# Last stage: the network leads by two steps, TensorE waits once per producer, node rows load behind the first turn, and VectorE shares both LayerNorms' last scalings

### What does this kernel compute?

```python
x = _layernorm(x + _L0_gnn_ref(x, edge_index, edge_attr_128, ...), axis=-1)
x = _layernorm(x + _L1_gnn_ref(x, edge_attr_3, edge_weight, src, dst, 50000, ...), axis=-1)

# the second layer, which is the last stage of the kernel
h = jax.nn.silu(emb @ mlp_w0 + mlp_b0)           # hidden0: 8 -> 64, per edge
h = jax.nn.silu(h @ mlp_w1 + mlp_b1)             # hidden1: 64 -> 64
w = (h @ mlp_w2 + mlp_b2).reshape(-1, 4, MUL)    # path weights: 64 -> 128
xs = s @ W_up0 / MUL ** 0.5                      # "up", here after the gather
xv = jnp.einsum('nmc,mk->nkc', v, W_up1) / MUL ** 0.5
ss = xs[senders]                                 # the gather of node rows
vv = xv[senders]
m0 = w[:, 0] * ss
m1 = w[:, 1][:, :, None] * ss[:, :, None] * Y1[:, None, :]
m2 = w[:, 2][:, :, None] * vv
m3 = w[:, 3] * (jnp.einsum('emc,ec->em', vv, Y1) / SQ3)
msg_s = jax.ops.segment_sum(jnp.concatenate([m0, m3], axis=1), receivers, ...)
msg_v = jax.ops.segment_sum(jnp.concatenate([m1, m2], axis=1), receivers, ...)
out_s = msg_s @ W_out0 / (2 * MUL) ** 0.5        # here before the sum
out_v = jnp.einsum('nmc,mk->nkc', msg_v, W_out1) / (2 * MUL) ** 0.5
```

### What does the change do?

- The hidden network leads by two steps in place of four (`LEAD = 2`); the stage has 61 steps in place of 63, and the lags of the node chunks shrink by four with it.
- TensorE drops waits that another of its waits already covers: one wait per producer is left before a group of products.
- The wait for the second part of the rounded weights moves from the front of TensorE's program to the first path weights.
- SyncE loads the node rows `x3s` only once the first turn has ended.
- In both LayerNorms, and in the paths that are not taken here, VectorE scales tiles 1 to 3 of each of the last eight chunks and ScalarE only tile 0; the store waits for both.

```diff
@@ -39,6 +39,7 @@
 BEHIND = 5
 ROWS = 100
 AHEAD = 4
+LAST = 8
 BN_EPS = 1e-5
 LN_EPS = 1e-5
 NO_ROW = 1 << 24
...
@@ -1238,7 +1240,8 @@
                 run(dve, NC, (lag + 4, lambda n, b: self.offset(dve, n, b)), *stages,
                     (lag + 1, lambda n, b: self.halves(dve, n, b)), (lag + 3, lambda n, b: self.invert(dve, n, b)),
                     (lag, lambda n, b: self.moments(dve, n, b)), (lag + 1, lambda n, b: self.square(dve, n, b)),
-                    (lag + 2, lambda n, b: self.variance(dve, n, b)), peeled=rounds)
+                    (lag + 2, lambda n, b: self.variance(dve, n, b)),
+                    (lag + 8, lambda n, b: self.scale_last(dve, n, b)), peeled=rounds)
 
             def moments(self, dve, n, b):
                 dve.wait_ge(self.u_ready, n * S + b + 1)
@@ -1295,11 +1298,27 @@
                                              in1=self.var[h][:, :], op0=ALU.mult, op1=ALU.mult)\
                         .then_inc(self.f_ready, 1)
 
+            def last(self, n, b):
+
+                return isinstance(n, int) and n * S + b >= NC - LAST
+
+            def scale_last(self, dve, n, b):
+
+                if self.last(n, b):
+                    h = b // QD
+                    dve.wait_ge(self.f_ready, n * QS + h + 1)
+                    wait_reuse(dve, self.o_store[h], n * 32)
+                    for j in range(1, TC):
+                        g = b % QD * TC + j
+                        ins = dve.tensor_scalar(self.o[h][:, b % QD, j, :], self.u[b][:, j, :],
+                                                self.var[h][:, g:g + 1], self.nb[h][:, g:g + 1], ALU.mult, ALU.add)
+                    ins.then_inc(self.l_ready, 1)
+
             def scale(self, act, n, b):
                 h = b // QD
                 act.wait_ge(self.f_ready, n * QS + h + 1)
                 wait_reuse(act, self.o_store[h], n * 32)
-                for j in range(TC):
+                for j in range(1 if self.last(n, b) else TC):
                     g = b % QD * TC + j
                     ins = act.activation(self.o[h][:, b % QD, j, :], self.u[b][:, j, :], ACT.Identity,
                                          bias=self.nb[h][:, g:g + 1], scale=self.var[h][:, g:g + 1])
@@ -1308,6 +1327,8 @@
             def store(self, eng, n, b):
                 if b % QD == QD - 1:
                     eng.wait_ge(self.o_ready, n * S + b + 1)
+                    if self.last(n, b):
+                        eng.wait_ge(self.l_ready, n * S + b + 1 - (NC - LAST))
                     for lo, hi in split_rows():
                         if self.out_wide is not None:
                             eng.dma_start(self.out_wide[bass.ds(n * QS + b // QD, 1), lo:hi, :]
@@ -1454,7 +1475,8 @@
             o_ready, a_done = sem("one_hot1_ready"), sem("messages1_added")
             m_store = [sem(f"messages1_stored{h}") for h in range(RP)]
             norm = Norm("norm1", sb, sem, out_tiles, None, LN_EPS)
-            STEPS = EC + 13
+            LEAD = 2
+            STEPS = EC + LEAD + 9
 
             def chunk_at(a, lag):
 
@@ -1485,6 +1507,7 @@
                             for h in range(RP):
                                 sp.wait_ge(m_store[h], 32 * uses(EPAIRS, h, RP))
                             return
+                        sp.wait_ge(t_done, 1)
                         for c in range(0, NC, QD):
                             load_quad(sp, xs, x1_tiles, x_load, norm.u_ready, c // S, c % S)
 
@@ -1494,8 +1517,10 @@
                 def _(pe):
                     def hidden0(i, k):
 
-                        wait_reuse(pe, r_h2, i)
-                        wait_reuse(pe, t_copied, k + 1)
+                        if k >= 0:
+                            pe.wait_ge(t_copied, k + 1)
+                        else:
+                            wait_reuse(pe, r_h2, i)
                         for v in range(TC):
                             mm = pe.matmul(p_xt[:, v * R:(v + 1) * R], w_mlp0[:, v, :], emb_t[:, i, :],
                                            start=True, stop=True)
@@ -1503,26 +1528,35 @@
 
                     def hidden1(i, k):
 
-                        pe.wait_ge(r_h1, i + 1)
-                        wait_reuse(pe, t_copied, k + 1)
+                        if k >= 0:
+                            pe.wait_ge(t_copied, k + 1)
+                        else:
+                            pe.wait_ge(r_h1, i + 1)
                         pe.matmul(p_xt[:, 0:CN], w_mlp1[:, :], h1[i % 2][:, :], start=True, stop=True)\
                             .then_inc(r_m1, 1)
 
                     def turn(k):
 
                         pe.wait_ge(g_done[k % ES], (k // ES + 1) * (16 * TC))
-                        wait_reuse(pe, t_copied, k)
-                        done = min(k + 4, EC)
-                        pe.wait_ge(r_h1, (done + 1) // 2)
-                        pe.wait_ge(r_h2, done // 2)
+                        done = k + LEAD
+                        if done > EC:
+                            pe.wait_ge(t_copied, k)
+                        elif done % 2:
+                            pe.wait_ge(r_h1, (done + 1) // 2)
+                        else:
+                            pe.wait_ge(r_h2, done // 2)
                         for j in range(TC):
                             mm = pe.transpose(p_xt[:, j * R:(j + 1) * R], xg[k % ES][:, j, :], ident[0:R, 0:R])
                         mm.then_inc(t_done, 1)
 
                     def path_weights(k):
                         i = k // 2
-                        pe.wait_ge(hl_ready, i + 1)
-                        wait_reuse(pe, w_copied, k)
+                        if k == 0:
+                            pe.wait_ge(wl_ready, 1)
+                        if k % 2 == 0:
+                            pe.wait_ge(hl_ready, i + 1)
+                        if k + LEAD >= EC:
+                            pe.wait_ge(w_copied, k)
                         for q in range(2):
                             for n, (w, v) in enumerate(((wm_hi, h2_hi), (wm_hi, h2_lo), (wm_lo, h2_hi))):
                                 mm = pe.matmul(p_w[q][:, 0:CN], w[:, k % 2, q, :], v[i % EP][:, :],
@@ -1530,14 +1564,13 @@
                         mm.then_inc(w_done, 1)
 
                     def up(k):
-                        pe.wait_ge(t_copied, k + 1)
-                        wait_reuse(pe, m_ready, k)
+                        if k + LEAD >= EC:
+                            pe.wait_ge(t_copied, k + 1)
                         pe.matmul(p_up[:, 0:CN], w_up[:, :], xt[k % 2][:, :], start=True, stop=True)\
                             .then_inc(u_done, 1)
 
                     def outputs(k):
                         pe.wait_ge(m_ready, k + 1)
-                        wait_reuse(pe, c3, k)
                         for q, w in ((0, w_outA), (1, w_outB)):
                             for j in range(TC):
                                 mm = pe.matmul(p_o[q][0:R, j * D:(j + 1) * D], m[k % 2][q][:, j * R:(j + 1) * R],
@@ -1551,10 +1584,12 @@
                             max_val=RING - 1,
                             skip_runtime_bounds_check_because="a place in the ring, made on the chip from compares")
                         chunks = min(c // 2 + 2 + c % 2, EC)
-                        pe.wait_ge(o_ready, c + 1)
-                        pe.wait_ge(c3, chunks)
-                        pe.wait_ge(mirrored, (chunks - 1) // RC + 1)
-                        wait_reuse(pe, norm.u_ready, c - 1)
+                        if c >= 2:
+                            pe.wait_ge(norm.u_ready, c - 1)
+                        else:
+                            pe.wait_ge(c3, chunks)
+                            pe.wait_ge(mirrored, 1)
+                            pe.wait_ge(o_ready, c + 1)
                         for j in range(TC):
                             for k in range(2):
                                 mm = pe.matmul(p_agg[c % 2][0:R, j * D:(j + 1) * D], hot[c % HOTS][:, 2 * j + k, :],
@@ -1563,9 +1598,8 @@
                         mm.then_inc(a_done, 1)
 
                     def program(slow):
-                        pe.wait_ge(wl_ready, 1)
                         for a in range(STEPS):
-                            k = a - 4
+                            k = a - LEAD
                             if 0 <= k < EC:
                                 turn(k)
                             if 0 <= k - 1 < EC:
...
@@ -1611,8 +1645,8 @@
 
                     def program(slow):
                         for a in range(STEPS):
-                            k = a - 4
-                            scaled = [] if slow else chunk_at(a, 26)
+                            k = a - LEAD
+                            scaled = [] if slow else chunk_at(a, 22)
                             if 0 <= k < EC:
                                 turned(k)
                             if a < EC:
...
@@ -1701,6 +1735,8 @@
 
                     def nodes(c):
 
+                        if 0 <= c - 9 < NC:
```

(16 more changed lines are left out.)

### What did one profiled run look like?

The page is one execution under the profiler, slowest core; times in us unless marked ns, Lnnn a source line. Parts: engine busy times, 40 slices in busy tenths (PEclk is TensorE's granted clock), DMA queues, the critical chain, the costliest instruction groups (busy, mean ns, idle before and its releaser), DMA issues. The chain is left out here.

```text
span 1463.3 us, 27431 instructions
## 1 busy us (share of the span) xinstructions
PE 1173.9 (80%) x7693; PEld 1031.7 (71%) x7693; DVE 1172.2 (80%) x2556; ACT 858.3 (59%) x1707; POOL 781.9 (53%) x643
## 2 busy tenths in 40 slices
PE   3699899999699999994544444079999999999981
PEld 1699799999577777773433333058888888888871
DVE  4567977776499999995867667149999999999992
ACT  0222322222478888883567777433677777777755
POOL 5888888881245555551333333288866566566000
PEclk9999999999799999997656665579999999999996
DMA  3999999993344444424999998463566666666433
GB/s 87 178 203 248 234 217 235 227 241 106 112 127 133 141 133 140 140 98 125 275 303 305 301 301 278 123 98 66 124 145 141 142 142 142 142 142 142 117 98 100
DMA packets 266570, 247.09 MB, mean 169 GB/s; under 512 B 38082, under 2 KB 254194, under 8 KB 260194
## 3 DMA queue, kind: packets, MB, share of 16 engines
q1 hardware_dynamic: 166835, 147.86, 42.5%
q0 software_dynamic: 36000, 51.67, 14.2%
q10 hardware_dynamic: 63609, 46.01, 10.4%
HBM read 155.43 MB, written 89.60 MB: 167 GB/s over the span
## 5 line engine op out<-in xcount | busy, mean ns | idle before, releaser
L1469 POOL DMA_INDIRECT x1g<-x_after_layer,src_all x200 | 277.0, 1385 | 145.5 <-PE p_xt L1519 84.4
L1304 ACT ACTIVATE norm_o<-norm_u,norm_nb,norm_var 125x128 f32<-125x128 f32 x800 | 321.1, 481 | 13.9 <-DVE norm_nb L1294 10.5
L223 POOL DMA_INDIRECT xg<-in_x_dram,src_all x200 | 258.6, 1293 | 71.6 <-issue 70.1
L1560 PEld LDWEIGHTS p_agg<-message_ring,hot 125*125 125x125 f32 x1600 | 188.6, 190 | 36.5 <-issue 33.4
L1398 PE MATMUL p_r<-ident,r 128*125 128x128 f32 x400 | 93.6, 424 | 146.3 <-POOL r L1372 132.5
L921 PE MATMUL p_agg<-message_ring,hot 125*125 x1600 | 192.9, 274 | 17.3 <-DVE hot L858 17.3
L1560 PE MATMUL p_agg<-message_ring,hot 125*125 x1600 | 195.2, 278 | 8.5 <-DVE norm_u L1698 8.5
L921 PEld LDWEIGHTS p_agg<-message_ring,hot 125*125 125x125 f32 x1600 | 184.2, 189 | 17.6 <-issue 17.6
L1398 PEld LDWEIGHTS p_r<-ident,r 128*125 128x125 f32 x400 | 87.2, 306 | 152.9 <-issue 89.8
L1246 DVE BATCH_NORM_STATS2 norm_st<-norm_u 125x6 f32<-125x128 f32 x800 | 173.1, 279 | 4.4
L1095 POOL TENSOR_TENSOR zt_rest<-zt_in,zt_rounded 128x500 fp32r<-128x500 f32 x75 | 120.5, 1607 | 85.7 <-ACT zt_rounded L1136 85.7
(11 more groups left out here) (206 smaller groups left out, 2419.6 us busy)
## 6 DMA issues: line engine op xcount, KB each, us to landing
xs<-in_x_dram SPq DMA_DIRECT2D x25, 896.0 KB
x2s<-in_x_dram SPq DMA_DIRECT2D x25, 896.0 KB
x_after_layer<-norm_o POOLq DMA_DIRECT2D x25, 896.0 KB, 9.8
x3s<-x_after_layer SPq DMA_DIRECT2D x25, 896.0 KB
out_dram<-norm_o ACTq DMA_DIRECT2D x25, 896.0 KB
z_transposed<-zt SPq DMA_DIRECT2D x75, 250.0 KB, 7.3
zt_in<-z_transposed SPq DMA_DIRECT2D x75, 250.0 KB
z_transposed<-y ACTq DMA_DIRECT2D x75, 250.0 KB, 2.3
```

What stands on the lines that cost most here:

```text
L223: pool.indirect_dma_start(out=xg[k % ES][:, j, :], out_offset=None, in_=x, in_offset=bass.IndirectOffsetOnAxis(ap=src_all[:, k * TC + j:k ...
L1304: ins = act.activation(self.o[h][:, b % QD, j, :], self.u[b][:, j, :], ACT.Identity, bias=self.nb[h][:, g:g + 1], scale=self.var[h][:, g:g ...
L1469: pool.indirect_dma_start(out=xg[k % ES][:, j, :], out_offset=None, in_=x1_dram, in_offset=bass.IndirectOffsetOnAxis(ap=src_all[:, k * TC ...
L1560: mm = pe.matmul(p_agg[c % 2][0:R, j * D:(j + 1) * D], hot[c % HOTS][:, 2 * j + k, :], ring[:, k:k + RING, :][:, bass.ds(at[j], 1), :] .re ...
```

### What were the times without the change?

| | |
|---|---|
| time, median of 3 runs | 1457.06 us (1448.08 to 1462.11) |
| time of the profiled execution | 1464.93 us |
| its span | 1463.3 us |
| TensorE busy | 1173.9 us (80%) |
| VectorE busy | 1172.2 us (80%) |
| ScalarE busy | 858.3 us (59%) |
| GpSimd busy | 781.9 us (53%) |

### Faster or slower?

New time over old: 0.9886, so faster.

The changed kernel takes 1441.15 us (median of 4 runs, 1436.37 to 1443.43) where the kernel before takes 1458.4 us (4 runs, 1448.08 to 1462.11). The ratio is 0.9886 with a 95% interval from 0.9849 to 0.9923: about 17 us, or 1.1%, faster.

What follows compares the result with a forecast made beforehand. The prediction took VectorE to set the pace through most of the last stage, so only three ends counted: 6 + 3.5 + 8.5 = 18 us, giving 1439 us, with a range from 1428 to 1452.

Steps and rivals of the forecast that it cites:

- First LayerNorm's end: End of the first LayerNorm: VectorE takes 18 of the last 24 scalings, the root is no longer queued; 6 us off.
- Start: Last stage's start: first turn no longer awaits the network's second pair, up to 5.7 us; 3.5 us taken, loads competing.
- Very end: End of the last stage: VectorE's 4.22 us wait goes and it scales 12 of the last 16 tiles; 8.5 us off.
- Middle: Between the last stage's ends: VectorE sets the pace, so TensorE's fewer waits are worth next to nothing; zero counted.
- The rival, a slower kernel: Shorter lead: 25 pairs stop TensorE for two 0.68 us subtractions, 34 us back, 1473 us; slower by over 1%: chance 0.08.

### Why the prediction held, and where its terms were off

The main cause of the gain is that VectorE shares the last scalings of both LayerNorms. With the sharing alone put into the kernel before, it took 1443.88 us against 1457.64; with it alone taken out of the changed kernel, that took 1457.66. In the traces it shortens the first LayerNorm's end from 14.52 to 9.35 us and the very end from 17.75 to 9.06, 13.9 of the 16.0 us that the changed kernel gains behind the first LayerNorm's last node sum. The forecast of 1439 us by three ends, and nothing in between, named the places rightly; its terms missed by these sizes.

- **First LayerNorm's end, forecast 6 us, measured 5.17.** VectorE was to take 18 of the last 24 tiles, and ScalarE's root of the variance to come sooner. The term was a little too large. ScalarE's price of 0.39 us per tile was read from a row and held. VectorE's was estimated at 0.22 us from statistics over the same tile, and a scaling takes 0.26: 15 in 3.94 us, 12 in 3.17. Besides, VectorE's first three scalings stand 0.77 us ahead of the variance that the root waits for; the forecast took the root as freed without looking at what the new work stands ahead of.
- **Start, forecast 3.5 us, measured 3.73.** The size came out by luck, for the step behind it was incomplete. The forecast took the first turn, TensorE's transposes of the first gathered rows, as held alone by the hidden network of the second pair of edge chunks, worth up to 5.7 us, and counted the later loading of node rows only as a cost. But the trace of the kernel before has those rows landing in the 2.36 us ahead of that turn, so that the shorter lead alone could win 2.4 us at most. With the lead of two and the loads put back to the start of the stage, the first node sum came 51.41 us behind the first gather, as before (51.36), and the rows of the first turn weren't there for 13.7 us; TensorE also stood for 7.33 us in that run, for no reason that the profile names. With the later loads and the lead of four the first node sum came after 50.70 us, and only with both after 47.63. In the changed kernel the first turn came 6.63 us earlier, 1.00 of it because TensorE's first product stood 3.65 us behind the first gather and not 4.65: it no longer waits for the rounded weights, which were themselves ready 0.62 us sooner. Then 2.9 us were lost again, in place of the 2.2 in the forecast: the second turn waited 2.93 us for its gathered rows, which came beside the loads.
- **Very end, forecast 8.5 us, measured 8.69.** VectorE's 12 tiles take 3.17 us and not 2.6, but ScalarE, which issues a store for 1.61 us first, ends its four 0.2 us behind them, so the miss cost nothing.
- **Middle, forecast zero, measured 1.07 us lost.** VectorE is busy for 99% of it in either kernel, and from chunk 40 to chunk 80 the node sums take 183.70 us before and 183.69 in the changed kernel. The forecast that fewer waits on TensorE are worth nothing under a full VectorE held. What was lost lies in two places: 1.25 us behind a store whose issue held ScalarE for 3.89 us and with it TensorE and VectorE, and 0.59 us where one more subtraction falls into the middle; the kernel before loses 0.75 us elsewhere.
- **The rival, a slower kernel, did not come.** With the shorter lead each of the 25 pairs was to stop TensorE for two lengths of VectorE's 0.68 us subtraction, which would have made 1473 us. In the middle that subtraction ends 1.79 us before the products that read it begin, and TensorE has no wait for it anywhere in the trace.

The price of ScalarE's scaling can also be had from the Trainium skill, "ScalarE: Activation LUTs", section "What ACT_TABLE_LOAD costs": there an instruction with a bias per partition takes about 280 ns and 0.833 ns per element, a further operand per partition about 93 ns, and instructions in a row overlap by about 93 ns. For 128 elements with bias and scale that makes an estimate of 480 ns for one and 387 ns in a row. The trace agrees: 481 ns is the mean of one, and 24 in 9.32 us are 388 ns each.

### What carries over to other kernels?

Where a stage is bound by one engine nearly all the time, look at its first and last microseconds. Here the engine that bounds it had nothing to do there, and the end waited for a serial run of small instructions on another one. Sharing that run paid 13.9 us; fewer waits on an engine that isn't the bound bought no step any time. Where two things hold the same instruction, as the network's second pair and the late gathered rows did here, a change that removes one of them pays little: either alone gave at most 0.7 us of the start, both together 3.7. And before spans of two profiles are compared, cut them at marks in the program: here 12.6 of 28.6 us of the difference lay ahead of the change.

### What did the runs show of the hardware that was not expected?

With the node rows loaded from the start of the stage, TensorE stood for 7.33 us in front of a product whose operands were ready, while the DMA engines' share, which adds up their queues, was 1.19; with the loads behind the first turn the same product waited 0.95 us for its Silu. The profile names no releaser. A candidate is the fetch of instructions: by the Trainium skill, "Runtime: NRT & Kernel Launch", section "Instruction fetch mechanics", a branch to code that isn't at hand makes the engine wait for a DMA that brings it. The last stage is entered by a branch, and DMA traffic of instructions is in the trace, but no run here shows that this is what TensorE waited for; the kernel before loads as early, at the same share of 1.19 from 950 to 960 us, and has no such stop in its start.

A scaling with two operands per partition lasts 0.344 us on VectorE (median of 48) and costs 0.26 us in a row, more than the 0.22 us of the statistics over the same 125x128 tile.

Gathered rows of the first chunk were in place at most 3.3 us after their last gather's issue ended (932.21 to 935.49 us) when no loads ran, and 7.4 us after (938.51 to 945.91 us) for the second chunk, beside the loads.

The issue of one store's transfer takes ScalarE 0.60 us in the changed kernel (median of 50), but up to 3.52 us; behind that one ScalarE's next copy came after 4.02 us of idle time.
